# Decoder layer kernel: third batch's input in the last norm's buffer, its first projection moved up, scales stored by rows

## What was changed

The transposed input of batch 2 is loaded into `z3`, the buffer of the last norm, early in the prologue. Its rounding and `project(2, 0)` are moved ahead of `turn_values(0, 0)`, in place of three waits and fillers, and `project_out(1, 0)` then waits until ScalarE has read `project(2, 0)`. The first two groups of row scales are transposed on TensorE, read by ScalarE and stored as 11 rows of 512 bytes in place of 1408 elements of 4 bytes. VectorE does `residual_1(0)` and `layer_norm_1(0)` ahead of `weigh_rows(8)`, `up_scales` is dropped, GpSimd rounds block 8 behind `rstd_1(0)`, TensorE turns block 7 ahead of `project(1, 0)`, the load of `c` for batch 1 moves up, and the first MLP chunk goes ahead of `turn_keys(1, 0)`.

```diff
+        third_x = z3[:, :, :].rearrange("p a (b c) -> p (a b) c", c=T)
+        def x_home(b):
+            return third_x if isinstance(b, int) and b == 2 else forget[:, :, :]
...
             def load_xT(b):
-                wait(sp, h_ready, b)
-                sp.dma_start(forget[:, :, :], xT[b]).then_inc(xT_loaded, 16)
+                if isinstance(b, int) and b == 2:
+                    sp.wait_ge(half_high, 6)
+                    sp.wait_ge(ig_low, 4)
+                else:
+                    wait(sp, h_ready, b)
+                sp.dma_start(x_home(b), xT[b]).then_inc(x_landed(b)[0], 16)
...
             def store_scales(k):
                 first, end, loads = SPREADS[k]
-                sp.wait_ge(row_scale_ready, loads)
...
+                if k < 2:
+                    sp.wait_ge(scales_read, k + 1)
+                    sp.dma_start(scratch[0, first * P:end * P].rearrange("(r p) -> r p", p=P),
+                                 scale_out[0:end - first, k, :]).then_inc(scales_stored[k], 16)
...
             load_rows(8)
             load_c(0)
+            load_xT(2)
             for q in range(9, 13):
                 load_rows(q)
             spread_scales(0)
             load_x(1)
             store_scales(1)
-            load_xT(2)
+            load_c(1)
...
@@ TensorE
-                pe.wait_ge(proj_read, b * PROJ + 5 + t)
+                if isinstance(b, int) and b == 1 and t == 0:
+                    pe.wait_ge(proj_read, 2 * PROJ + 1)
+                else:
+                    pe.wait_ge(proj_read, b * PROJ + 5 + t)
...
+            turn_scales(0)
             keep_busy(28)
             pe.wait_ge(xg_ready, 1)
...
             turn_rows(6)
-            keep_busy(40)
+            turn_rows(7)
+            keep_busy(16)
             project(1, 0)
-            turn_rows(7)
             turn_rows(8)
...
             keep_busy(28)
-            pe.wait_ge(inp_ready, 2)
-            keep_busy(40)
-            pe.wait_ge(h_ready, 2)
-            keep_busy(36)
+            turn_scales(1)
+            project(2, 0)
             turn_values(0, 0)
...
             project_out(1, 1)
-            project(2, 0)
...
             project(2, 2)
+            mlp_up(0, 0, 0, [0])
             turn_keys(1, 0)
-            mlp_up(0, 0, 0, [0])
             turn_keys(1, 1)
@@ ScalarE
             read_projection(1, 5)
+            split_x(2)
             keep_rows(9)
+            read_scales(1)
             split_states(1)
             square(1)
-            keep_rows(10)
-            split_x(2)
-            for q in range(11, 13):
+            read_projection(2, 0)
+            for q in range(10, 13):
                 keep_rows(q)
-            read_projection(2, 0)
@@ GpSimd
             split_x(1)
+            round_rows(6)
             rms_scale(0)
-            for q in range(6, 9):
-                round_rows(q)
+            round_rows(7)
             rstd_1(0)
+            round_rows(8)
...
             newton(0, 1)
+            split_x(2)
             round_rows(12)
             sum_blocks(1)
-            split_x(2)
@@ VectorE
             mean_square(0)
-            weigh_rows(8)
             residual_1(0, 0)
             residual_1(0, 1)
             layer_norm_1(0)
+            weigh_rows(8)
             for q in range(9, 11):
                 weigh_rows(q)
-            up_scales()
```

More of the change, by code:

```diff
@@ L106, in decoder_layer @@
         scale_rows = sb("scale_rows", [P, ROWS * P])
+        scale_out = sb("scale_out", [IB, 2, P])
         forget = sb("forget", [P, DB, T])
@@ L181, in part_16, with scales_ps @@
             return slot_ps[:, s, part * 512:part * 512 + n // 2].bitcast(F16)
+        def scales_ps(k):
+            first, end, _ = SPREADS[k]
+            return slot_ps[0:end - first, 1, 512:512 + P]
         def blocks(t, h):
@@ L236, in decoder_layer @@
         row_scale_ready = sem("row_scale_ready")
-        up_scale_ready = sem("up_scale_ready")
+        scales_turned = sem("scales_turned")
+        scales_read = sem("scales_read")
         row_inv_ready = sem("row_inv_ready")
@@ L245, in decoder_layer @@
         xT_loaded = sem("xT_loaded")
+        third_loaded = sem("third_loaded")
         x_loaded = sem("x_loaded")
@@ L327, in decoder_layer, with x_landed @@
         out_stored = [sem(f"out_stored{par}") for par in range(2)]
+        def x_landed(b):
+            if isinstance(b, int) and b == 2:
+                return third_loaded, 16
+            return xT_loaded, b * 16 + 16 if isinstance(b, int) and b < 2 else b * 16
         block = ctx.enter_context(nc.Block())
@@ L370, in store_scales @@
                 first, end, loads = SPREADS[k]
-                sp.wait_ge(row_scale_ready, loads)
[L372 to L376, removed]
+                if k < 2:
[3 more added lines that the diff above has]
+                else:
+                    sp.wait_ge(row_scale_ready, loads)
+                    sp.dma_start(scratch[0, first * P:end * P].rearrange("(r p) -> p r", p=P),
+                                 row_scale[:, first:end],
+                                 allow_slow_non_contiguous=True).then_inc(scales_stored[k], 16)
             def spread_scales(k):
@@ L431, in _ @@
             spread_scales(2)
-            load_c(1)
             load_x(2)
@@ L474, in project @@
                         pe.wait_ge(ig_low, 2 * m)
-                if k < 2:
+                if k == 0 and isinstance(b, int) and b == 2:
+                    pe.wait_ge(proj_read, PROJ + 5)
+                elif k < 2:
                     wait(pe, z1_ready, b * TB - TB + k + 1)
@@ L601, in turn_rows @@
                 wait(pe, rows_kept, q - 1)
+                if q == UP_LOADS:
+                    pe.wait_ge(scales_read, 2)
                 r = ring[:, q % RING, :]
@@ L615, in turn_rows, with turn_scales @@
                 last.then_inc(rows_turned, 1)
+            def turn_scales(k):
+                first, end, loads = SPREADS[k]
+                pe.wait_ge(row_scale_ready, loads)
+                nc.tensor.transpose(scales_ps(k), row_scale[:, first:end],
+                                    identity[:, :]).then_inc(scales_turned, 1)
             def warm_up():
@@ L784, in read_projection @@
                 act.wait_ge(proj_done, b * PROJ + k + 1)
+                if isinstance(b, int) and b == 2 and k == 0:
+                    act.wait_ge(h_ready, 2)
                 if m == 1:
@@ L804, in split_x @@
             def split_x(b):
-                act.wait_ge(xT_loaded, b * 16 + 16)
+                act.wait_ge(*x_landed(b))
                 wait(act, proj_done, b * PROJ)
-                nc.scalar.activation(x_high[:, :, :], forget[:, :, :], ACT.Identity,
+                nc.scalar.activation(x_high[:, :, :], x_home(b), ACT.Identity,
                                      bias=zero_bias[:, :]).then_inc(x_high_ready, 1)
@@ L930, in keep_rows, with read_scales @@
                                      bias=half_bias[:, :]).then_inc(rows_kept, 1)
+            def read_scales(k):
+                first, end, _ = SPREADS[k]
+                act.wait_ge(scales_turned, k + 1)
+                nc.scalar.activation(scale_out[0:end - first, k, :], scales_ps(k), ACT.Identity,
+                                     bias=zero_bias[0:end - first, :],
+                                     scale=1.0 / QMAX if k == 1 else 1.0
+                                     ).then_inc(scales_read, 1)
             def decay():
@@ L1013, in _ @@
             keep_rows(3)
+            read_scales(0)
             split_states(0)
@@ L1150, in split_x @@
                 pool.wait_ge(x_high_ready, b + 1)
-                nc.gpsimd.tensor_tensor(x_low[:, :, :], forget[:, :, :],
+                nc.gpsimd.tensor_tensor(x_low[:, :, :], x_home(b),
                                         x_high[:, :, :].bitcast(F32),
@@ L1604, in read_down @@
                     dve.wait_ge(scales_spread[2], 16)
+                    dve.wait_ge(x_high_ready, 3)
+                    dve.wait_ge(x_low_ready, 3)
                 dve.wait_ge(down_done, n + 1)
@@ L1652, in weigh_rows @@
                                      row_scale[:, cols]).then_inc(row_inv_ready, 1)
[L1654 to L1658, removed]
             def biases():
```

## The computation

```python
# x: (8, 256, 512); 8 batches of 256 tokens
i, f, g = x @ Wi.T, x @ Wf.T, x @ Wg.T
a = sigmoid(f); h = linear_scan(a, silu(i) * (1 - a))      # over the tokens
xg = h * silu(g)
x = layernorm(x + (xg * rsqrt(mean(xg**2) + eps) * w_norm) @ Wo.T)
x = layernorm(x + wkv(w, u, k=x, v=ctx))                   # second scan over the tokens
# int8-style quantise/dequantise by rows (scale = max|v|/127) of x, h and both weights
gate, up = split(q(x) @ q(w_gate_up).T)                    # 2 x 1408
x = layernorm(x + q(silu(gate) * up) @ q(w_down).T)
```

## The kernel as it stood

| quantity | value |
| --- | --- |
| median of three runs | 437.93 us |
| the profiled execution's own time | 437.96 us |
| its span | 436.2 us |
| TensorE / VectorE / ScalarE / GpSimd busy | 86% / 84% / 74% / 54% |
| granted TensorE clock, all stretches looked at from 20 to 130 us | 1.00 |
| VectorE busy from 60 to 66 us and from 66 to 75 us | 5.93 us of 6, 8.76 us of 9 |
| VectorE busy from 97 to 105 us and from 105 to 120 us | 1.78 us of 8, 14.20 us of 15 |
| keys of batch 1 turned (TensorE, L516), first half | 103.31 us |
| first MLP matmul (TensorE, L561) | 104.02 us |

### Profiler output for the unedited kernel

The page is one execution under the profiler, slowest core; times in us unless marked ns, Lnnn a source line. Parts: engine busy times, 40 slices in busy tenths (PEclk is TensorE's granted clock), DMA queues, the critical chain, the costliest instruction groups (busy, mean ns, idle before and its releaser), DMA issues.

```text
span 436.2 us, 7947 instructions
## 1 busy us (share of the span) xinstructions
PE 374.5 (86%) x2778; PEld 291.9 (67%) x2800; DVE 366.6 (84%) x620; ACT 320.8 (74%) x421; POOL 234.9 (54%) x283
## 2 busy tenths in 40 slices
PE   5898879999897899979997999899989998476873
PEld 4797779887875597749764976497748774233331
DVE  2869769693999799989888988989898989899484
ACT  4587298739925799588957896689759984985671
POOL 3536544741653864757365834594359437636451
PEclk9899999999999999999999999999999999879898
DMA  8758434464020002030203020302030202000101
GB/s 285 295 192 186 107 136 162 154 79 134 4 98 1 2 2 74 0 122 0 74 1 122 3 72 2 120 0 72 0 120 0 72 0 72 13 12 2 49 13 63
DMA packets 13344, 31.75 MB, mean 73 GB/s; under 512 B 4865, under 2 KB 4865, under 8 KB 13313
## 3 DMA queue, kind: packets, MB, share of 16 engines
q1 hardware_dynamic: 13312, 31.35, 22.5%
HBM read 27.14 MB, written 4.21 MB: 72 GB/s over the span
## 4 chain that ended last, share of the span: by engine, by line
ACT 22%; DVE 21%; PE 19%; issue 19%; POOL 12%; DMA 5%; POOLq 0%; ACTq 0%; DVEq 0%; SPq 0%
PE proj_ps L460 14%; POOL ring L1228 3%; DMA ring<-w_gate_up_dram 3%; PE slot_ps L561 2%; POOL x_low L1151 2%; ACT L942 2%; ACT hqT L915 2%; ACT ring L901 2%; ACT L946 2%; DVE stats L1444 2%; DVE inp L1417 2%; DVE x_max L1533 2%; ACT turn_ps L855 2%; POOL gate L1168 1%; PE slot_ps L627 1%
## 5 line engine op out<-in xcount | busy, mean ns | idle before, releaser
L561 PE MATMUL slot_ps<-w1q,xqT 128*128 128x512 bf16 (+1 forms) x377 | 81.6, 367 | 10.8 <-ACT xqT L892 7.6
L1228 POOL TENSOR_TENSOR ring<-ring 128x512 f32<-128x512 f32 (+1 forms) x48 | 60.5, 1262 | 22.7 <-ACT ring L901 22.7
L561 PEld LDWEIGHTS slot_ps<-w1q,xqT 128*128 128x128 bf16 x384 | 36.8, 99 | 48.7 <-issue 8.2
L460 PE MATMUL proj_ps<-x_high,proj_high 128*128 128x256 f32 x384 | 64.8, 290 | 4.7 <-DVE proj_low L1394 2.0
L460 PE MATMUL proj_ps<-x_low,proj_high 128*128 128x256 f32 x384 | 62.3, 284 | 0.0
L460 PE MATMUL proj_ps<-x_high,proj_low 128*128 128x256 f32 x384 | 62.1, 284 | 0.0
L460 PEld LDWEIGHTS proj_ps<-x_high,proj_high 128*128 128x128 f32 x384 | 53.4, 190 | 8.1 <-issue 6.8
L460 PEld LDWEIGHTS proj_ps<-x_low,proj_high 128*128 128x128 f32 x384 | 53.4, 191 | 0.0
L460 PEld LDWEIGHTS proj_ps<-x_high,proj_low 128*128 128x128 f32 x384 | 53.2, 190 | 0.0
L901 ACT ACTIVATE ring<-ring,zero_bias,x_scale 128x512 f32<-128x512 f32 (+1 forms) x48 | 36.9, 772 | 13.6 <-DVE ring L1556 13.5
L1203 POOL TENSOR_TENSOR den<-den,q_state 128x512 f32<-128x512 f32 x16 | 27.6, 1731 | 33.8 <-ACT q_state L861 33.4
(11 more groups left out here) (133 smaller groups left out, 849.5 us busy)
## 6 DMA issues: line engine op xcount, KB each, us to landing
ring<-w_gate_up_dram SPq DMA_DIRECT2D x11, 512.0 KB, 4.6
forget<-xT_dram SPq DMA_DIRECT2D x8, 512.0 KB, 3.3
x_sb<-x_dram SPq DMA_DIRECT2D x8, 512.0 KB, 3.4
c_sb<-cT_dram SPq DMA_DIRECT2D x8, 512.0 KB, 4.2
out_dram<-z SPq DMA_DIRECT2D x16, 256.0 KB, 2.0
ring<-w_down_dram SPq DMA_DIRECT2D x4, 704.0 KB, 4.6
scale_rows<-scratch_dram SPq DMA_DIRECT2D x2, 704.0 KB, 5.5
x<-wfT_dram SPq DMA_DIRECT2D x2, 512.0 KB, 5.0
```

Of the source, the lines that this page charges most:

```text
L460: last = nc.tensor.matmul(out, a, b, start=(i == 0), stop=(i == len(terms) - 1))
L561: last = nc.tensor.matmul(slot_ps[:, s, half * 512:half * 512 + width], xqT[:, par, d, t * P:(t + 1) * P], w1q[:, d, half * I + at:half * ...
L1228: nc.gpsimd.tensor_tensor(hid, hid, gate_buf[:, at:at + width], ALU.mult).then_inc(hid_ready, 1)
```

## Expected

The prologue before 130 us was taken as one chain through all engines, its gain shifting loop and end equally. Gains of 1.5 to 3 us were summed to 2.5 us: 437.9 - 2.5 = 435.4 us, range 432.6 to 437.4 us.

## Measured

Run time went up by 0.54%.

The changed kernel took 440.91 us (median of 31 runs, 438.26 to 443.13) against 438.32 us for the kernel before in the same comparison (31 runs, 435.33 to 440.70). The ratio is 1.0054, with a 95% interval of 1.0037 to 1.0071: slower by half a per cent, where 435.4 us had been forecast. The profiled execution took 441.13 us, with a span of 439.3 us against 436.2.

The account below looks back on a forecast made before the run.

Parts of the forecast that it names:

- The stores by rows: Prologue, VectorE: with the store by rows and the residual ahead of block 8, the first residual starts 3.4 us earlier.
- Half of that gain lost to waiting for the low part: Prologue: low part, after GpSimd's Newton step, done at 77.2 us; values turn at 80.2 us, only 1.5 us earlier.
- the projection takes about 3 us: Prologue, TensorE: third batch's first projection, behind the low part at 77.2 us, takes about 3 us; values then turn.
- 3 us less work before the first MLP chunk: Prologue, TensorE: 3 us less work ahead of the first MLP chunk, which starts near 100.8 in place of 104.02 us.
- The strongest way to slower: Prologue: batch 1's values, weight blocks and output projection wait longer; everything 2 us later, 439.5 us; slower by over 0.2%: 0.07.

## Looking back

### Why the prediction was wrong

**The main cause.** The third batch's first projection, moved ahead of batch 0's values, made the kernel slower; the rest of the change made it faster. On one chip the changed kernel took 440.56 us, the same kernel with that projection and the fillers (`keep_busy`, transposes whose result nobody reads) back in their old place 435.68 us, and the kernel before 438.35 us. The move costs in two ways. It leaves TensorE idle for 4.4 us and later for 2.9 us, the granted clock falls from 2.4 to 1.2 GHz, and the work behind runs at half speed: with fillers in both idle stretches the kernel took 437.25 us, 0.9922 of the kernel before (0.9889 to 0.9954). Unfilled it took 440.91, 440.53 and 440.56 us in three comparisons (ratios 1.0054, 0.9960 and 1.0033), and with one stretch filled 441.61 or 441.26 us on the same chip as the 437.25 us. And it holds the values behind a projection that isn't needed yet: with the clock kept they turned 9.24 us behind the start of the fillers, and 5.93 us with the projection back in its place. In the traces the clock is worth 3.3 us and the order 2.8 us at the turning of batch 0's MLP inputs. The second shows only in part in the times, 436.3 us with the projection back against 437.25 us with the idle stretches filled, since the trace of the former has more half-clock stretches behind that point.

**The stores by rows: right.** The prediction said that block 8 landed 12.18 us after its issue because of the store of four-byte elements, and that the first norm would be 3.4 us earlier. With the stores by rows alone the residual moved from 49.81 to 47.08 us and the time fell to 0.9940 of before (0.9904 to 0.9975). With block 8 also behind the residual the changed kernel had it at 47.49 us in an execution that started 0.87 us late, so 3.2 us. The Trainium skill, "DMA: Bandwidth & Descriptors", section Specifications, puts the smallest transfer at line rate at 512 bytes, which these rows have and the elements have not. The traces agree: packets under 512 bytes fell from 4865 to 2038, and the 512 KB load issued second behind the store took 6.7 us in place of 12.1 us to land.

**Half of that gain lost to waiting for the low part: near in size, by another wait.** It was forecast that values would turn at 80.2 us, behind a low part done at 77.2 us and a projection of 3 us. With the clock kept they turned at 80.80 us. But the low part was forecast to wait for GpSimd's Newton step, and GpSimd's timeline in the changed kernel shows another wait:

```profile
70.80 3.69 POOL L1251 TENSOR_TENSOR den<-den,q_state 128x512 f32<-128x512 f32 x2 [3.76 <-ACT q_state L900]
...
76.11 2.43 POOL L1199 TENSOR_TENSOR x_low<-z,x_high 128x1024 fp32r<-128x1024 f32 x1 [1.62 <-ACT x_high L846]
```

The Newton step ended at 74.49 us, and GpSimd then idled 1.62 us for the high part, which ScalarE made from 74.89 to 76.04 us. The prediction had no term for that; the low part was done at 78.54 us, 1.3 us later than forecast (0.87 us of it is the late start of this execution), and at 77.75 us in the kernel with both gaps filled. That the two waits end so close together was luck.

**The step that failed first: "the projection takes about 3 us".** The prediction put the projection behind 4 us of idle time, in place of fillers that were there in the kernel before, and charged it at the duration that rows at full clock show. Nothing in the sum stood for the clock. The granted clock was 0.50 from 78 to 82 us and the projection took 5.25 us, 2.2 us over its term. With the 1.3 us by which the low part came late, that makes the 3.5 us by which the values missed the forecast (83.73 against 80.2 us). And a second idle stretch, which the departure of the same projection had opened ahead of weight block 14, cost another 1.2 us. Filling both took 3.3 us off the way to the inputs. All stretches of the kernel before from 20 to 130 us had a granted clock of 1.00, and the sum carried that over to a kernel without the fillers. With those fillers removed from the kernel before, TensorE idled 4.37 us and the clock fell to 0.50 there as well. The Trainium skill, "TensorE: Matmul & The Clock Gate", section "What's actually happening", says that a gate passes only a part of the clock pulses according to how busy the engine has been; the traces agree, with a clock of 1.00 up to 74 us and 0.50 behind the idle stretch.

**The step that failed second: "3 us less work before the first MLP chunk".** Where the projection stood before, it was on no chain. The chain of waits of the kernel before, over the time in which it ran (91.37 to 94.3 us) and after:

```profile
82.83 4.08 DMA ring<-w_down_dram
...
86.93 1.63 DVE row_max L1645
...
91.23 1.54 DVE row_max L1645
...
93.06 2.15 DVE x L1526 x2
...
95.87 1.14 DVE x_max L1533
...
97.43 1.52 ACT num L885 x2
```

There the end is set by the load of a weight block, its weighing, and the second norm; the projection fitted beside them. Taking it out shortened the way from values to inputs by 0.2 us (17.27 to 17.11 with the clock kept), not by 3. The first MLP chunk did start at 101.30 us with both gaps filled, near the 100.8 us of the forecast, but from the inputs on (3.39 us in place of 5.01) because it had been put ahead of the keys; and behind the inputs that kernel gained nothing (337.6 us to the end against 337.2). The chain begins with the turning of rows that lets that load go, and the values and rows are exactly what the move pushed back.

**The strongest way to slower, as named, hit the number by chance.** It had values at 83.7 us and an end at 439.5 us, because the values wait for the new projection. They turned at 83.73 us and the kernel took 440.91 us, but because of the half clock and in spite of the first gain, which that account left out.

**What stays open.** Filling one idle stretch alone gave its 2.1 us or 1 us in the stretch concerned but no lower median (441.61 and 441.26 us). Each trace has two half-clock stretches in the loop, costing 1.0 us each, at places where the trace with both gaps filled has none: one round took 45.95 to 45.97 us in place of 44.96, and a later one 34.80 to 34.83 us in place of 33.85. Why the stretches in the loop move when only the prologue is changed is open. The 3.3 us of the clock are therefore shown for the prologue; a difference between medians also holds what the loop happens to lose. The kernel before took 438.32, 440.66, 442.43 and 438.35 us in four comparisons, the last and the second on the same chip, while the changed kernel stayed at 440.91, 440.53 and 440.56 us; in one comparison it was therefore the faster one (0.9960). The store of small elements is a candidate for that spread: block 8 took 12.18 us to land in one trace and 13.12 us in another. But of the spread within one comparison it is not the whole reason, as the changed kernel, which has that store by rows, still took 438.26 to 443.13 us.

### What to carry to other kernels

When a change puts real work where fillers stood, look at when its operands are ready: idle time there can cost the clock, and then the real work is what runs at half speed. Fillers up to the moment of the operands belong to such a move. Look at every operand: the one that comes last can be another engine's. Before counting shorter work as gain, check that it stands on the chain of waits at its old place, and that its new place does not stand ahead of something that does.

### What the runs showed of the hardware

A store of 5.5 KB in four-byte elements landed 12.5 us after its issue, and the two 512 KB loads issued behind it took 12.18 and 12.1 us; with the store as 11 rows, the second of them (the load of c) took 6.7 us.

Half-clock stretches also come where nothing was changed, in the loop too. Both traces of the kernel with the projection back have them near 114 and 274 us; the kernel with the stores by rows alone has neither. Near 114 us TensorE had idled 2.20 us ahead of it, against 1.34 us in the kernel with the stores alone; but with the second gap filled 2.20 us idle near 119 us left the clock at 1.00. Here is 273 to 280 us (length, busy time of TensorE's matmuls, its weight loads, VectorE, ScalarE and GpSimd, granted clock, DMA share, GB/s), first with the projection back, then with the stores by rows alone:

```profile
273.00:280.00 7.00, 5.70 (x26) 2.44 (x24) 5.22 (x11) 5.09 (x6) 2.85 (x5) 0.76 0.40 150
```

```profile
273.00:280.00 7.00, 5.23 (x33) 2.81 (x32) 6.60 (x14) 5.17 (x7) 1.76 (x5) 1.00 0.53 187
```

A loop round in which one falls takes 45.94 us in the kernel with the projection back, in place of 44.8 to 45.0 us. So that kernel, 2.4 us ahead of the stores by rows alone at the inputs of batch 0 (93.92 and 96.28 us), ended level with it (spans 433.7 and 433.5 us): it lost 0.5, 1.0 and 1.0 us in three stretches between one turning of inputs and the next. The changed kernel has such a round of 45.94 us as well, near 238 us in one trace and between 190 and 198 us in the two others. What puts such a stretch at one place in one kernel and at another in the next was not found.
